# Two-layer metaformer: the channel stage keeps raw tokens and applies the second norm after the fetch

## The chip, the cores and the metric

One core of one Trainium2 chip runs the whole program. The metric is the device time of one execution in microseconds (us). Engines are named as in the profile: PE is TensorE, PEld its weight loads, DVE is VectorE, ACT is ScalarE, POOL is GpSimd and SP is the queue from which most DMAs are issued (SPq in a row).

## The reference, cut to what matters

The input is `x` of 32 images, 128 channels, 64 by 64. Layer 0 is a Hermite-polynomial mix of channels and a recurrence over tokens; it is not touched. Layer 1, which the change is in, is:

```python
x = x + L1_conv_ref(ln_c(x), kernel)          # 4x4 blur of every channel, on the normed x
t = to_tokens(x)                              # (image, 4096 tokens, 128 channels)
n = ln_t(t)                                   # mean and variance over the channels of a token
logits = einsum('bsd,ed->bse', n, gate_w) + gate_b        # 64 experts
probs = softmax(logits, axis=1)               # over the 4096 tokens
vals, idx = top_k(probs, 8)                   # per image and expert
pooled = einsum('bked,bke->bed', n[idx], vals)            # weighted sum of 8 normed tokens
out = ffn_of_expert(pooled)
t = t + scatter(out * vals at idx)
```

`ln_c` and `ln_t` are the same formula with eps 1e-6 and 1e-5: `(v - mean) / sqrt(var + eps)` over the 128 channels of one position.

## The kernel before, in words

The program runs five stages one after the other (`run_phases`, each engine waits for all at each border): A is the Hermite layer, B the recurrence, C the **channel stage** (blur, second norm, gates, top 8, pooling), D the experts, E the spreading of the outputs. The change lies in C: `sync_c`, `tensor_c`, `scalar_c`, `gpsimd_c` and `vector_c`, one function for each queue.

Stage C works on tiles of 128 channels by 512 tokens, 8 tiles to an image, two images (a pair) side by side: even tiles are of the pair's first image, odd ones of its second. There are 256 tiles, so 256 steps, 16 (`PT`) to a pair, 16 pairs. `pipeline_c` writes out the order of every queue by hand: in step c each engine calls its own `step`, which works at different offsets: c+6 adds the y of layer 0, c+4 takes the moments of the first norm and writes `blur_in`, c does the blur, c-2 has the tokens of the second norm. m is c mod 16; the pair before the current one goes through its selection at fixed m. Within a queue all is in order, and semaphores tie the queues together.

What a step does before the change, by queue:

- **POOL**, `scale_and_shift` twice (L1123 to L1129), for the token moments of c-2 and the channel moments of c+4: add eps (4 columns), minus the mean, a power of -1/2 on 4 columns (L1127), the shift. Then `x_ring += y` for tile c+6 (L1153, 128x512). At m = 6 (`GATHER_AT`) eight indirect DMAs fetch the chosen token rows (L1163).
- **PE**: at odd m four transposes of `logits_tm` (`turn_logits`), four of x3 of c-2 and four of x2 of c+4 (all L996), the blur against a band matrix (L1036, its transposes' output normalised in between by ACT), and the gates of c-2: four products with 128 tokens stationary and the 64 gates moving (L1048), which leave logits with tokens on the partitions.
- **DVE**, `token_moments` for c-2 and c+4 (L1196, L1204), the blur added to x (L1257), every second step the gate products of a pair of tiles times `root_t` into `logits_tm` (L1283), and the selection: part_top (L1273), top (L1211), `max_index` at m = 4 (L1218), `match_replace` at m = 6 (L1224), four masks at m = 7 to 10 (L1232), the weighted sum of eight rows at m = 11 (L1244, L1248), and pooled at m = 12 (L1294).
- **ACT**: the turned logits to SBUF with the bias (L1090), four normalising copies of x3 into `tokens` (L1064), four of x2 into `blur_in` (L1064), and two exponentials at m = 4 (L1074).
- **SP**: x3 out (L951), x1 in for c+8 (L923), once in a pair, at m = 0, the next pair's y in two DMAs of 2 MB (L930), tokens out (L971), prob out at m = 12 (L978).

The waits that tie PE to the step before the last are these two, in `tensor_c`:

```python
wait_c(pe, tokens_ready, r, n - 2)        # n = c - 2, ahead of the x3 transposes
wait_c(pe, blur_in_ready, r, n - 2)       # n = c + 4, ahead of the x2 transposes
```

Stage A (not touched) holds two patterns that the change uses in C: `by_place` transposes (every fourth token, L558), and a norm factor that goes to memory in 16-byte pieces (`rstd_dram`, L492) and comes back as a line on all partitions (`rstd_rows`, L497).

Of the kernel before, what the change touches and what calls it, by code (L numbers as in the profile page):

```python
# [21 lines left out]
ALU = mybir.AluOpType  # L22
# [3 lines left out]
P = 128  # L26
# [25 lines left out]
def metaformer(nc, x, herm_w, ffn_w, ffn_v, gamma, beta, blur, gate_w, gate_b, w1, w2, out, scratch):  # L52
# [5 lines left out]
    TOK = 512  # L58
# [10 lines left out]
    x1_dram, wx_dram, y_dram, x3_dram, prob_dram, expert_dram, *token_dram, rstd_dram = scratch  # L69

    ctx = ExitStack()
    with ctx:
# [212 lines left out]
        mom_c = sb("mom_c", [P, 2, SUB, 2], scope=scope_c)  # L285
        root_c = sb("root_c", [P, 2, SUB], scope=scope_c)
        eps_sum_c = sb("eps_sum_c", [P, 2, SUB], scope=scope_c)
# [4 lines left out]
        mom_t = sb("mom_t", [P, 2, SUB, 2], scope=scope_c)  # L292
        root_t = sb("root_t", [P, 2, 2, SUB], scope=scope_c)
        eps_sum_t = sb("eps_sum_t", [P, 2, SUB], scope=scope_c)
        minus_t = sb("minus_t", [P, 2, SUB], scope=scope_c)
        shift_t = sb("shift_t", [P, 2, SUB], scope=scope_c)
        tokens = sb("tokens", [P, 4, SUB, P], scope=scope_c)
        logits_tm = sb("logits_tm", [P, 4, SUB, 2, E], scope=scope_c)
# [4 lines left out]
        minus_max = sb("minus_max", [P, 1], scope=scope_c)  # L303
        exp_sum = sb("exp_sum", [P, 3], scope=scope_c)
# [5 lines left out]
        chosen_rows = sb("chosen_rows", [P, 8, P], scope=scope_c)  # L310
        pool_sum = sb("pool_sum", [P, 2, P], scope=scope_c)
# [15 lines left out]
        root_c_ready = sem("root_c_ready")  # L327
# [8 lines left out]
        root_t_ready = sem("root_t_ready")  # L336
        shift_t_ready = sem("shift_t_ready")
        tokens_ready = sem("tokens_ready")
        gated = sem("gated")
        logits_tm_ready = sem("logits_tm_ready")  # L340
        logits_turned = sem("logits_turned")
# [37 lines left out]
        def coming_pair(r, c):  # L379

            m = c % PT
            pair = 2 * r + c // PT - (1 if m < 4 else 0)
            return (pair if not isinstance(r, int) or 0 <= pair < PAIRS else None), m
# [25 lines left out]
        bias1_loaded = sem("bias1_loaded")  # L409
# [15 lines left out]
        outputs_ready = sem("outputs_ready")  # L425
# [480 lines left out]
        def sync_c(sp):  # L906
# [18 lines left out]
            def load_y(r, pair):  # L925
                for img in range(2):
                    b = 2 * pair + img
                    src = (y_dram[b, :, :] if isinstance(r, int)
                           else y_dram[bass.ds(4 * r + b, 1), :, :].rearrange("a p n -> p (a n)"))
                    sp.dma_start(y_ring[:, b % 4, :], src).then_inc(y_loaded[b % 4], 16)  # L930
# [3 lines left out]
            load_y(0, 0)  # L934
# [4 lines left out]
            def token_rows(c):  # L939

                part = slice((c % 2 * IMG_TILES + c % PT // 2) * TOK, (c % 2 * IMG_TILES + c % PT // 2 + 1) * TOK)
                return token_dram[c // PT % 2][part, :].rearrange("(s p) d -> p s d", p=P)

            def step(r, c, has):
                if has(0):
# [5 lines left out]
                    sp.dma_start(at(x3_dram, r, c), x_ring[:, c % PT, :]).then_inc(x3_stored[c % 4], 16)  # L951
                if has(8) and c >= 0:
# [5 lines left out]
                if has(PT) and c % PT == 0 and c >= 0:  # L958

                    if not isinstance(r, int) or c:  # L960
                        wait_c(sp, x2_ready, r, c - 1)
                        sp.sem_inc(passed, 1)
                    load_y(r, c // PT + 1)
                if has(-4):
# [4 lines left out]
                    wait_c(sp, tokens_ready, r, n)  # L969
# [15 lines left out]
        def tensor_c(pe):  # L985
# [13 lines left out]
            def step(r, c, has):  # L999
                coming, m = coming_pair(r, c)  # L1000
                pair, _ = pair_of(r, c)

                def turn_logits(q):
                    pe.wait_ge(logits_tm_ready, 8 * coming + q + 1)

                    if q == 4 and pair is not None:
                        pe.wait_ge(pooled_ready, 2 * pair + 2)
                    elif not isinstance(coming, int) or 8 * coming + q:
                        pe.wait_ge(logits_ready, 8 * coming + q)
                    turn(p_turned, logits_tm[:, q % 4, :, :, :].rearrange("p s i e -> p (s i e)"), logits_turned)  # L1010
# [30 lines left out]
                if has(-2):  # L1041

                    n = c - 2
                    if n % 2 == 0:
                        wait(pe, logits_tm_ready, r, n // 2 - 1, unroll=PT)
                    out = p_gates.rearrange("p (s i e) -> p s i e", s=SUB, i=2)
                    for s in range(SUB):
# [492 lines left out]
```

## Time and profile before

| what | value |
|---|---|
| median of 3 runs | 5387.83 us (5381.35 to 5387.9) |
| profiled execution | 5399.58 us, span 5397.7 us |
| mean granted PE clock | 0.903 |
| busy in the span | PE 83%, DVE 76%, POOL 43%, ACT 34% |
| stage C, first to last x_ring add on POOL | 3100.7 to 4788.4 us |

The profile lists each engine's instructions with their starts. In a timeline row the columns are the start in us, the time until the end of the merged group in us, the engine, the line, the operation, output and inputs with partitions x elements, a count, and in brackets how long the engine had been idle before and what ended that. Operations on one engine overlap a little, so what an operation takes of a queue is read from one start to the next. Granted clock 1.00 stands for 2.4 GHz, 0.50 for 1.2 GHz. A row of a stretch gives its start and end, its length, the busy time (and instructions) of PE, PEld, DVE, ACT and POOL, then the granted clock, the busy share of the DMA engines and what they moved in GB/s.

### The profile page before, as it was taken

What the parts mean: (1) busy time and instruction counts of PE and PEld (TensorE: products, weight loads), DVE (VectorE), ACT (ScalarE), POOL (GpSimd) and SP (SyncE); (2) the same over time, 40 slices, a digit from 0 to 9 for tenths busy, and PEclk for the clock granted to TensorE, in tenths of its full rate; (3) what the DMA queues carried; (4) which work ended last, traced back from release to release, by engine and by line L of the source; (5) the groups of instructions that cost most, each with busy time, mean ns of one, the idle gap of its engine ahead of it and who ended that gap; (6) DMA issues with size and microseconds to landing.
All of it is one profiled execution on the core that took longest, in us unless ns stands there. A gap on an engine that the chain in (4) does not pass through costs nothing. (4 is left out here: it accounts for less than half of the span.)

```text
span 5397.7 us, 79869 instructions
## 1 busy us (share of the span) xinstructions
PE 4500.9 (83%) x17745; PEld 2651.8 (49%) x17745; DVE 4083.7 (76%) x12816; ACT 1834.7 (34%) x4139; POOL 2305.7 (43%) x3490
## 2 busy tenths in 40 slices
PE   8999999999999999999788477677677777755777
PEld 4444444444444444444333166666566666642333
DVE  8999999999999999999777466676676667761443
ACT  2222222222222222222166355555455555540000
POOL 3333333333333333333200077777777777750000
PEclk9999999999999999999889688888888888877666
DMA  2333333333333333333399955555555555549899
GB/s 74 108 111 89 109 107 93 109 104 96 107 92 108 107 93 108 106 94 107 106 374 398 365 194 167 165 195 196 164 168 190 197 170 169 184 132 392 327 413 372
DMA packets 508306, 939.09 MB, mean 174 GB/s; under 512 B 68720, under 2 KB 202288, under 8 KB 491504
## 3 DMA queue, kind: packets, MB, share of 16 engines
q1 hardware_dynamic: 503280, 925.41, 51.6%
q0 software_dynamic: 4608, 9.45, 0.7%
q14 instruction: 319, 2.61, 0.2%
q8 instruction: 99, 1.62, 0.1%
HBM read 496.94 MB, written 437.78 MB: 173 GB/s over the span
## 5 line engine op out<-in xcount | busy, mean ns | idle before, releaser
L541 PE MATMUL psum<-basis,herm 128*128 128x512 f32 x4608 | 2148.1, 593 | 0.0
L541 PEld LDWEIGHTS psum<-basis,herm 128*128 128x128 f32 x4608 | 820.2, 191 | 738.3 <-issue 672.5
L697 DVE SCALAR_TENSOR_TENSOR basis<-z,basis 128x512 f32<-128x512 f32 x1792 | 1127.9, 676 | 0.0
L592 ACT ACTIVATE z<-psum 128x512 f32<-128x512 f32 x256 | 152.9, 597 | 1938.7 <-PE psum L527 1938.7
L618 POOL TENSOR_TENSOR var_eps<-moments,eps_t 128x4 f32<-128x4 f32 x256 | 140.9, 550 | 1340.7 <-DVE moments L675 891.5
L620 POOL TENSOR_TENSOR rstd<-var_eps,minus_half 128x4 f32<-128x4 f32 x512 | 680.3, 1329 | 40.2
L1036 PE MATMUL psum<-band,blur_in 128*128 128x320 f32 (+4 forms) x2944 | 660.4, 378 | 1.7 <-ACT blur_in L1064 1.7
L1064 ACT ACTIVATE tokens<-psum,shift_t,root_t 128x128 f32<-128x128 f32 x1024 | 386.3, 460 | 723.2 <-POOL shift_t L1129 585.2
L1036 PEld LDWEIGHTS psum<-band,blur_in 128*128 128x128 f32 x2944 | 541.1, 209 | 113.2 <-issue 18.3
L996 PE MATMUL psum<-ident,x_ring 128*128 128x128 f32 x2048 | 338.2, 305 | 233.3 <-ACT tokens L1064 109.6
L670 DVE BATCH_NORM_STATS2 sub_stats<-psum 128x6 f32<-128x128 f32 x2048 | 452.1, 283 | 3.2 <-PE psum L558 1.7
L1064 ACT ACTIVATE blur_in<-psum,shift_c,root_c 128x128 f32<-128x128 f32 x1024 | 386.8, 463 | 128.7 <-POOL shift_c L1129 114.0
L1048 PE MATMUL psum<-gates_c,x_ring 128*128 128x64 f32 x2048 | 284.7, 284 | 172.1 <-DVE logits_tm L1283 172.1
L1153 POOL TENSOR_TENSOR x_ring<-x_ring,y_ring 128x512 f32<-128x512 f32 x256 | 391.3, 1529 | 62.3 <-DMA x_ring<-x_dram 45.0
L1446 PE MATMUL psum<-prob_in,chosen 64*128 64x512 f32 x512 | 297.1, 863 | 144.6 <-DMA x_in<-x_dram 82.2
L996 PEld LDWEIGHTS psum<-ident,x_ring 128*128 128x128 f32 x2048 | 266.5, 160 | 267.0 <-POOL x_ring L1153 135.3
L583 ACT ACTIVATE z_tm<-psum,shift,rstd 128x128 f32<-128x128 f32 x1024 | 381.6, 452 | 18.7 <-DVE shift L683 18.7
L1048 PEld LDWEIGHTS psum<-gates_c,x_ring 128*128 128x128 f32 x2048 | 264.5, 201 | 176.6 <-DVE logits_tm L1283 176.6
L817 PE MATMUL psum<-chunk,v_t 128*128 128x512 f32 x624 | 290.8, 627 | 70.3 <-ACT chunk L879 36.2
L1476 DVE TENSOR_TENSOR x_in<-psum,x_in 128x512 f32<-128x512 f32 x256 | 168.5, 688 | 215.7 <-PE psum L1446 214.3
L840 DVE SCALAR_TENSOR_TENSOR chunk<-chunk,norm_a,psum 128x512 f32<-128x512 f32 x316 | 235.1, 747 | 118.7 <-DMA chunk<-wx_dram 46.2
L1127 POOL TENSOR_TENSOR root_c<-eps_sum_c,minus_half 128x4 f32<-128x4 f32 x256 | 280.5, 1096 | 22.1
(134 smaller groups left out, 5601.3 us busy)
## 6 DMA issues: line engine op xcount, KB each, us to landing
chunk<-wx_dram SPq DMA_DIRECT2D x40, 2048.0 KB, 19.6
x_in<-in_x_dram SPq DMA_DIRECT2D x256, 256.0 KB, 3.0
x_dram<-x SPq DMA_DIRECT2D x256, 256.0 KB, 2.1
rstd_rows<-rstd_dram SPq DMA_DIRECT2D x256, 256.0 KB, 3.6
wx_dram<-wx SPq DMA_DIRECT2D x32, 2048.0 KB, 6.6
y_dram<-chunk SPq DMA_DIRECT2D x32, 2048.0 KB, 18.8
x_ring<-x_dram SPq DMA_DIRECT2D x256, 256.0 KB, 3.0
y_ring<-y_dram SPq DMA_DIRECT2D x32, 2048.0 KB, 11.9
```

Of the source, the lines that this page charges most:

```text
L541: mm = pe.matmul(p_conv[c % 2][:], herm[:, k, :], basis[:, c % 2, k, :], start=(k == 0), stop=(k == DEG))
L583: ins = act.activation(dst[:, at], src[:, at], func, bias=bias[:, j:j + 1], scale=scale[:, j:j + 1])
L620: pool.tensor_tensor(result, added_eps[:, k, :], minus_half[:], ALU.pow).then_inc(ready, 1)
L670: ins = dve.bn_stats(parts[:, k, j, :], src[:, j * P:(j + 1) * P])
L697: dve.scalar_tensor_tensor(basis[:, k, d, :], z2[:, k, :], float(CENTRE[d]), basis[:, k, d - 2, :], ALU.subtract, ALU.mult).then_inc(basis ...
L817: pe.matmul(banks[k], v_t[:], before, start=True, stop=True).then_inc(product_done[k], 1)
L996: mm = pe.transpose(bank[:, j * P:(j + 1) * P], src[:, j * P:(j + 1) * P], ident[:])
L1036: mm = pe.matmul(p_blur[c % 2][:, lo - first:hi - first], blur_in[:, n % 8, s % SUB * P:(s % SUB + 1) * P], band_cols[:, lo - s * P + P:hi ...
L1048: mm = pe.matmul(out[:, s, n % 2, :], x_ring[:, n % PT, s * P:(s + 1) * P], gates_c[:], start=True, stop=True)
L1064: ins = act.activation(dst[:, at], src[:, at], ACT.Identity, bias=bias[:, j:j + 1], scale=scale[:, j:j + 1])
L1153: pool.tensor_tensor(x_rows, x_rows, y_rows, ALU.add).then_inc(x2_ready, 1)
L1446: pe.matmul(banks[t][:], chosen[half, c, :], prob_in[half, c, t * TOK:(t + 1) * TOK], start=True, stop=True).then_inc(spread, 1)
```

## The change

Tokens go to memory raw (as rows of 130 numbers: 128 channels, mean, variance), in an order that makes a partition's four tokens contiguous. The gates are the stationary operand and 512 tokens of x move, so logits come out with experts on the partitions and need no turn; the norm factor is multiplied in by DVE from `rows_c`, a line that goes through memory (`root_dram`). POOL takes one power over 8 columns for both norms of a step. Fetched rows get their norm on the fetched ones: POOL takes eight roots, DVE multiplies them into the weights and subtracts the weighted mean at the end. The gate bias moves into the exponent's bias. Each pair's y is loaded in eight parts for each image, at m = 0 to 7. The selection runs two steps later.

```diff
-        LOGITS_AT = {(2 * q + 5) % PT: q for q in range(IMG_TILES)}
+        LOGITS_AT = {(2 * q + 6) % PT: q for q in range(IMG_TILES)}
-        PART_TOP_AT = {10: 0, 14: 1, 0: 2, 3: 3}
-        MASK_AT = {7: 0, 8: 1, 9: 2, 10: 3}
-        TOP_AT, EXP_AT, PLACE_AT, MARK_AT, GATHER_AT, SUM_AT, POOLED_AT, STORE_AT = 3, 4, 4, 6, 6, 11, 12, 12
+        PART_TOP_AT = {9: 0, 13: 1, 1: 2, 5: 3}
+        MASK_AT = {9: 0, 10: 1, 11: 2, 12: 3}
+        TOP_AT, EXP_AT, PLACE_AT, MARK_AT, GATHER_AT, CHOSEN_AT, SUM_AT, POOLED_AT, STORE_AT = 5, 6, 6, 8, 8, 12, 13, 14, 14
...
@@ sync_c @@
-            def load_y(r, pair):
+            def load_y(r, pair, part):
+                at = slice(part * TOK, (part + 1) * TOK)
                 for img in range(2):
                     b = 2 * pair + img
...
+                    sp.dma_start(y_ring[:, b % 4, at], src).then_inc(y_loaded[b % 4], 16)
...
+                if has(-3) and c % 2 == 1:
+                    n = c - 3
+                    wait_c(sp, root_ready, r, n + 7)
+                    sp.sem_inc(passed, 1)
+                    sp.dma_start(root_dram[n // 2 % 2, :, :].rearrange("i (p s) -> p i s", p=P),
+                                 root[:, (n + 2) % 4:(n + 2) % 4 + 2, SUB:2 * SUB]).then_inc(root_stored, 16)
+                if has(-4) and c % 2 == 0:
+                    n = c - 4
+                    k = n // 2 % 2
+                    wait(sp, root_stored, r, n // 2, per=16, unroll=PT)
+                    sp.sem_inc(passed, 1)
+                    if not isinstance(r, int) or n >= 4:
+                        wait(sp, logits_ready, r, n // 2 - 2, unroll=PT)
+                        sp.sem_inc(passed, 1)
+                    for img in range(2):
+                        sp.dma_start(rows_c[img * E:(img + 1) * E, k, :], root_dram[k, img, :].partition_broadcast(E))\
+                          .then_inc(rows_c_loaded[k], 16)
...
-                if has(PT) and c % PT == 0 and c >= 0:
+                if has(PT - c % PT) and c % PT < IMG_TILES and c >= 0:
...
-                    load_y(r, c // PT + 1)
+                    load_y(r, c // PT + 1, c % PT)
...
@@ tensor_c @@
-                if coming is not None and m in LOGITS_AT:
-                    turn_logits(LOGITS_AT[m])
+                if has(-6) and c % 2 == 0:
+                    n = c - 6
+                    wait(pe, logits_ready, r, n // 2 - 1, unroll=PT)
+                    for img in range(2):
+                        wait_c(pe, x3_ready, r, n + img)
+                        pe.matmul(p_gates[img * E:(img + 1) * E, :], gates_c[:], x_ring[:, (n + img) % PT, :],
+                                  start=True, stop=True).then_inc(gated, 1)
...
-                    wait_c(pe, tokens_ready, r, n - 2)
-                    turn(p_x3[n % 2], x_ring[:, n % PT, :], x3_turned)
+                    wait_c(pe, tokens_ready, r, n - 2, per=2)
+                    by_place = x_ring[:, n % PT, :].rearrange("p (q j) -> p j q", j=SUB)
+                    for j in range(SUB):
+                        mm = pe.transpose(p_x3[n % 2][:, j * P:(j + 1) * P], by_place[:, j, :], ident[:])
...
-                    for s in range(SUB):
-                        mm = pe.matmul(out[:, s, n % 2, :], x_ring[:, n % PT, s * P:(s + 1) * P], gates_c[:],
-                                       start=True, stop=True)
-                    mm.then_inc(gated, 1)
...
@@ scalar_c @@
-                    wait_c(act, shift_t_ready, r, n)
-                    normalise(tokens[:, n % 4, :, :].rearrange("p s d -> p (s d)"), p_x3[n % 2],
-                              root_t[:, n // 2 % 2, n % 2, :], shift_t[:, k, :], tokens_ready)
+                    wait_c(act, parts_t_done, r, n)
+                    act.activation(tokens[:, n % 4, :, 0:P], p_x3[n % 2].rearrange("p (s d) -> p s d", s=SUB), ACT.Copy)\
+                       .then_inc(tokens_ready, 1)
...
+                if has(-2):
+                    n = c - 2
+                    wait_c(act, mom_t_ready, r, n)
+                    act.activation(tokens[:, n % 4, :, P:P + 2], mom[:, n % 2, SUB:2 * SUB, :], ACT.Copy)\
+                       .then_inc(tokens_ready, 1)
...
@@ gpsimd_c: one chain in place of two scale_and_shift @@
+                    if has(-2):
+                        wait_c(pool, mom_t_ready, r, c - 2)
+                    if has(4):
+                        wait_c(pool, mom_c_ready, r, c + 4)
+                    pool.tensor_tensor(var_sum[:, k, lo:hi], mom[:, k, lo:hi, 1], both_eps[:, lo:hi], ALU.add).then_inc(var_ready, 1)
+                    if has(4):
+                        pool.tensor_tensor(minus_c[:, k, :], mom[:, k, 0:SUB, 0], minus_one[:], ALU.mult).then_inc(minus_ready, 1)
...
+                    pool.tensor_tensor(root[:, c % 4, lo:hi], var_sum[:, k, lo:hi], half8[:, lo:hi], ALU.pow).then_inc(root_ready, 1)
...
+                        pool.tensor_tensor(shift_c[:, k, :], minus_c[:, k, :], root[:, c % 4, 0:SUB], ALU.mult)\
...
+                if pair is not None and m == CHOSEN_AT:
+                    alone(pool, rows_landed, 8 * 16 * (pair + 1))
+                    pool.tensor_tensor(chosen_var[:], chosen_rows[:, :, P + 1], eps_t8[:], ALU.add).then_inc(chosen_step, 1)
+                    pool.wait_ge(chosen_step, 2 * pair + 1)
+                    pool.tensor_tensor(chosen_root[:], chosen_var[:], half8[:], ALU.pow).then_inc(chosen_step, 1)
...
@@ vector_c, SUM_AT @@
+                    alone(dve, chosen_step, 2 * pair + 2)
+                    dve.tensor_tensor(weight[:], weight[:], chosen_root[:], ALU.mult).then_inc(weight_scaled, 1)
...
+                    dve.tensor_scalar(pool_out[:], pool_sum[:, 1, 0:P], pool_sum[:, 1, P:P + 1], None, ALU.subtract)\
+                       .then_inc(pool_step, 1)
...
@@ vector_c, every second step @@
-                    wait_c(dve, gated, r, n)
-                    wait_c(dve, root_t_ready, r, n, per=3)
-                    scale = root_t[:, n // 2 % 2, :, :].rearrange("p i s -> p s i").unsqueeze(3).to_broadcast([P, SUB, 2, E])
-                    dve.tensor_tensor(logits_tm[:, n // 2 % 4, :, :, :], p_gates.rearrange("p (s i e) -> p s i e", s=SUB, i=2),
-                                      scale, ALU.mult).then_inc(logits_tm_ready, 1)
+                    wait_c(dve, gated, r, n + 1)
+                    wait(dve, rows_c_loaded[n // 2 % 2], r, n // 4, per=32, unroll=PT // 2)
+                    dve.sem_inc(passed, 1)
+                    dve.tensor_tensor(logits[:, (c - 6) // PT % 2, q * TOK:(q + 1) * TOK], p_gates, rows_c[:, n // 2 % 2, :],
+                                      ALU.mult).then_inc(logits_ready, 1)
```

## Rows read from the trace of the kernel before

**Rows 1.** Busy time by engine: one pair, gather to gather; then three quiet steps.
```profile
3680.63:3787.21 106.58, 80.49 (x488) 70.81 (x487) 75.72 (x310) 56.78 (x142) 83.46 (x153) 0.85 0.56 183
...
3743.07:3757.70 14.63, 12.73 (x88) 11.07 (x86) 10.66 (x53) 6.69 (x18) 13.49 (x28) 1.00 0.84 308
```

**Rows 2.** Timeline of POOL, m = 2 of a pair and the next step's first instruction.
```profile
3752.82 0.21 POOL L1123 TENSOR_TENSOR eps_sum_t<-mom_t,eps_t 128x4 f32<-128x4 f32 x1
...
3753.32 1.02 POOL L1127 TENSOR_TENSOR root_t<-eps_sum_t,minus_half 128x4 f32<-128x4 f32 x1
...
3756.23 1.52 POOL L1153 TENSOR_TENSOR x_ring<-x_ring,y_ring 128x512 f32<-128x512 f32 x1
3757.70 0.20 POOL L1123 TENSOR_TENSOR eps_sum_t<-mom_t,eps_t 128x4 f32<-128x4 f32 x1
```

**Rows 3.** Timeline of POOL: steps' first instructions, m = 4, 5, 7, 11, 12, 15, 4; a stretched power.
```profile
3662.34 0.20 POOL L1123 TENSOR_TENSOR eps_sum_t<-mom_t,eps_t 128x4 f32<-128x4 f32 x1 [4.96 <-DVE mom_t L1204]
...
3670.73 0.20 POOL L1123 TENSOR_TENSOR eps_sum_t<-mom_t,eps_t 128x4 f32<-128x4 f32 x1 [3.52 <-DVE mom_t L1204]
...
3690.42 0.21 POOL L1123 TENSOR_TENSOR eps_sum_t<-mom_t,eps_t 128x4 f32<-128x4 f32 x1
...
3703.55 2.06 POOL L1127 TENSOR_TENSOR root_c<-eps_sum_c,minus_half 128x4 f32<-128x4 f32 x1
...
3713.37 0.20 POOL L1123 TENSOR_TENSOR eps_sum_t<-mom_t,eps_t 128x4 f32<-128x4 f32 x1
...
3721.36 0.20 POOL L1123 TENSOR_TENSOR eps_sum_t<-mom_t,eps_t 128x4 f32<-128x4 f32 x1 [3.02 <-DVE mom_t L1204]
...
3738.17 0.20 POOL L1123 TENSOR_TENSOR eps_sum_t<-mom_t,eps_t 128x4 f32<-128x4 f32 x1
...
3768.82 0.20 POOL L1123 TENSOR_TENSOR eps_sum_t<-mom_t,eps_t 128x4 f32<-128x4 f32 x1 [4.95 <-DVE mom_t L1204]
```

**Rows 4.** Who waited longest in stage C (3440 to 4760 us): total, times, longest.
```profile
ACT tokens L1064 <- DMA token_dram<-tokens: 108.3, 11, 11.6
```

**Rows 5.** DMA issues: line's names, count, KB each, median us to landing.
```profile
x_dram<-x SPq DMA_DIRECT2D x256, 256.0 KB, 2.1
rstd_rows<-rstd_dram SPq DMA_DIRECT2D x256, 256.0 KB, 3.6
...
y_ring<-y_dram SPq DMA_DIRECT2D x32, 2048.0 KB, 11.9
...
rstd_dram<-rstd SPq DMA_DIRECT2D x256, 2.0 KB, 2.7
```

**Rows 6.** The one power on 1 column in the trace: duration ns min/median/max.
```profile
L637 POOL TENSOR_TENSOR bn_tmp<-bn_tmp,minus_half x1: 547/547/547, 2689.2 to 2689.2; 128x1 f32<-128x1 f32 x1
```

**Rows 7.** Timeline of PE: a quiet step of stage C, from gates to gates.
```profile
3750.89 1.06 PE L1048 MATMUL psum<-gates_c,x_ring 128*128 128x64 f32 x8
3751.78 0.61 PE L996 MATMUL psum<-ident,logits_tm 128*128 128x128 f32 x4
3752.22 0.60 PE L996 MATMUL psum<-ident,x_ring 128*128 128x128 f32 x4
3753.07 0.63 PE L996 MATMUL psum<-ident,x_ring 128*128 128x128 f32 x4 [0.25 <-ACT blur_in L1064]
...
3755.76 1.06 PE L1048 MATMUL psum<-gates_c,x_ring 128*128 128x64 f32 x8
```

**Rows 8.** Timeline of PE in stage A: the strided transposes, and a 512-column product.
```profile
1500.45 0.63 PE L558 MATMUL psum<-ident,x 128*128 128x128 f32 x4
...
1504.79 1.02 PE L571 MATMUL psum<-x,w_c 128*128 128x512 f32 x2
```

**Rows 9.** Timeline of DVE: the first instructions of two steps that follow without a gap.
```profile
3750.09 0.88 DVE L1196 BATCH_NORM_STATS2 parts_t<-psum 128x6 f32<-128x128 f32 x4
...
3753.29 0.88 DVE L1196 BATCH_NORM_STATS2 parts_t<-psum 128x6 f32<-128x128 f32 x4
```

**Rows 10.** Timeline of ACT: the four copies into blur_in of a step.
```profile
3751.42 1.50 ACT L1064 ACTIVATE blur_in<-psum,shift_c,root_c 128x128 f32<-128x128 f32 x4
```

More of the change, by code:

```diff
@@ L291, in metaformer @@
         parts_t = sb("parts_t", [P, 2, SUB, 6], scope=scope_c)
[L292 to L298, printed above, removed]
+        ROW = P + 2
+        tokens = sb("tokens", [P, 4, SUB, ROW], scope=scope_c)
+        rows_c = sb("rows_c", [P, 2, TOK], scope=scope_c)
         logits = sb("logits", [P, 2, T], scope=scope_c)
@@ L999, in step @@
             def step(r, c, has):
[L1000 to L1010, printed above, removed]
-                if coming is not None and m in LOGITS_AT:
-                    turn_logits(LOGITS_AT[m])
+                pair, m = pair_of(r, c)
+                if has(-6) and c % 2 == 0:
[5 more added lines that the diff above has]
+                                  start=True, stop=True).then_inc(gated, 1)
                 if has(-2):
@@ L1058, in tensor_c @@
+                    pe.transpose(p_turned[:, 0:P], pool_out[:], ident[:]).then_inc(pool_turned, 1)
             pipeline_c(pe, step)
         def scalar_c(act):
-            def normalise(dst, src, scale, bias, done):
-                for j in range(SUB):
-                    at = slice(j * P, (j + 1) * P)
-                    ins = act.activation(dst[:, at], src[:, at], ACT.Identity, bias=bias[:, j:j + 1],
-                                         scale=scale[:, j:j + 1])
-                ins.then_inc(done, 1)
@@ new lines, in gpsimd_c @@
+            pool.wait_ge(diag_step, 8)
+            def step(r, c, has):
+                if has(-2) or has(4):
+                    k = c % 2
+                    lo, hi = (0 if has(4) else SUB), (2 * SUB if has(-2) else SUB)
+                    if has(-2):
[5 more added lines that the diff above has]
+                        pool.tensor_tensor(minus_c[:, k, :], mom[:, k, 0:SUB, 0], minus_one[:], ALU.mult).then_inc(minus_ready, 1)
+                    if has(0) and (not isinstance(r, int) or c >= 0):
+                        alone(pool, blur_in_ready, 2 * PT * r + c + 1)
+                    if not isinstance(r, int) or c >= 6:
+                        alone(pool, root_stored, 16 * (PT * r + (c - 4) // 2))
+                    wait_c(pool, var_ready, r, c + 4)
+                    pool.tensor_tensor(root[:, c % 4, lo:hi], var_sum[:, k, lo:hi], half8[:, lo:hi], ALU.pow).then_inc(root_ready, 1)
+                    if has(4):
+                        wait_c(pool, root_ready, r, c + 4)
+                        wait_c(pool, minus_ready, r, c + 4)
+                        wait_c(pool, blur_in_ready, r, c + 2)
+                        pool.tensor_tensor(shift_c[:, k, :], minus_c[:, k, :], root[:, c % 4, 0:SUB], ALU.mult)\
+                            .then_inc(shift_c_ready, 1)
@@ L1160, in step @@
                     if not isinstance(pair, int) or pair:
-                        alone(pool, pool_step, 8 * pair)
+                        alone(pool, pool_step, 9 * pair)
                     for k in range(8):
@@ L1191, in vector_c, with token_moments @@
             dve.wait_ge(masked, 4)
-            def token_moments(r, n, given, src, parts, parts_done, values, ready, used):
+            def token_moments(r, n, given, src, parts, parts_done, first, ready, used, back):
                 wait_c(dve, given, r, n)
@@ L1197, in token_moments @@
                 ins.then_inc(parts_done, 1)
-                wait_c(dve, used, r, n - 2)
+                for s, ahead, per in used:
+                    wait_c(dve, s, r, n - back + ahead, per=per)
                 if not isinstance(r, int) or n >= 2:
@@ L1203, in token_moments @@
                 for j in range(SUB):
-                    ins = dve.bn_aggr(values[:, n % 2, j, :], parts[:, n % 2, j, :])
+                    ins = dve.bn_aggr(mom[:, n % 2, first + j, :], parts[:, n % 2, j, :])
                 ins.then_inc(ready, 1)
```

158 lines of the change are left out of this document (73 added, 85 removed).

## The prediction

> **What bounds the kernel now.** I read the busy time by stretches first. One pair of stage C, from gather to gather, takes 106.58 us, and no engine is full in it: POOL is busy for 83.46, PE 80.49, DVE 75.72, ACT 56.78 [rows 1]. The reader is to see there that the bound changes within the pair. So I read POOL's timeline next. In a quiet step POOL has no gap: from its first instruction to the next step's it is 4.88 us, two powers of 1.02 and an add of 1.47 among them [rows 2], and four such steps in a row take 19.53 (3738.17 to 3757.70) [rows 2, 3]. In the other steps it waits for a lump. The sixteen steps add up to the pair: 8.39 at m = 4 (the index search on DVE), 19.69 for m = 5 and 6 (two quiet steps and a gather of 9.9), 22.95 for the four at m = 7 to 10 (masks on DVE; a power among them takes 2.06 in place of 1.02), 7.99 at m = 11 (the sum), 16.81 for m = 12 to 14, 19.53 for m = 15 to 2, and 11.12 at m = 3 [rows 2, 3]. The waits name the last: ACT stood 108.3 us, 11 times, before `tokens` until the token store had landed [rows 4], behind the y loads of 2 MB that take 11.9 us [rows 5].
>
> **The change part by part.**
>
> *y in parts.* At m = 3 the excess over a quiet step is 6.24 us a pair. The bytes stay; they come as 512 KB in each of eight steps. I take the 6.24 as gone; what DMA then has to carry is in a rival.
>
> *POOL's step.* One add, one minus, one power of 8 columns, one shift, the y add. From the first add to the power it is 0.50, the y add takes 1.47 (3756.23 to 3757.70), and of the 2.91 between the first power's start and the y add 2.04 are two powers; the rest is two shifts with their gaps and the other pair of small instructions, so I count 0.22 for a shift and its gap [rows 2]. No row has a power of 8 columns. Its ends are 1.02 (width costs nothing) and 2.04 (twice the 4 columns). The nearest rows are a power on 1 column at 0.547, DVE idle [rows 6], and 1.02 on 4 [rows 2]: 0.158 for a column, so 1.02 + 4 x 0.158 = 1.65. I take that. The step is 0.50 + 1.65 + 0.22 + 1.47 = 3.84, with the ends 3.21 and 4.23.
>
> The Trainium skill (GPSIMD Engine Reference, section 3.1) puts an elementwise operation at about 2.6 cycles for an element of a core, by which four more columns would cost some 9 ns; by the rule alone the sum below is that of the second rival. The rows speak against it for a power: 0.16 us a column.
>
> *PE's step.* From gates to gates a quiet step takes 4.87; 0.41 of it is a wait ahead of the x2 transposes (3752.22 + 0.44 to 3753.07), and 0.44 the turn of the logits (3751.78 to 3752.22), which goes: 4.02 [rows 7]. The transposes that take every fourth token are in stage A at 0.63 for four against 0.60 here, and a 512-column product there spans 1.02 against 1.06 for the eight records of the gates [rows 7, 8]. So the gates gain nothing by standing still, and PE's step is about 4.0, now in lumps: both tiles' gates ahead of the transposes of every even step.
>
> *DVE and ACT.* A DVE step is 3.20 [rows 9]. The logits multiply stays (other operands, half a step's share each); what is added is a few short instructions a pair. It no longer waits for POOL, but for a line from memory. ACT gives up three of four token copies and the logits copy; at 56.78 of 106.58 it was no bound [rows 1], and it ends a step with one more small copy, on which the next x3 transposes now wait.
>
> *The loop.* PE of step c waits for ACT of c-2. Once round is the two sets of transposes (0.9), DVE's moments (under 3.20), POOL up to the shift (0.50 + 1.65 + 0.22 = 2.37), ACT's four copies (1.50 [rows 10]) and its tail copy (about 0.3, an estimate from the 1.50 for four): 8.2 for two steps, 4.1 a step. POOL 3.84, PE 4.0 and the loop 4.1 lie close, and three queues that are nearly full do not run at the best of them. I take 4.4 for a quiet step, half way from 4.0 to today's 4.88; both are its ends.
>
> *SP.* It gains, every second step, a store of the roots (16-byte pieces) and two loads, and waits for that store behind the next x3. The x1 load and token store queue behind them; x1 is wanted by POOL two steps later, some 8.8 us against 3 to 4 us for such a load, so nothing waits in the forecast.
>
> *Moved selection.* The lumps keep their size and run two steps later. POOL gets a second power over 8 columns at m = 12 (0.50 + 1.65 + 0.08, about 2.2); the sum waits for it, and gets two short instructions (0.2).
>
> **The sum for a pair:** six quiet steps (m = 0 to 4, 7) 26.4; m = 5 with the top search 4.9; m = 6 the index search 8.4 as today; m = 8 3.84 + 9.9 = 13.8; m = 9 to 11 under masks 3 x (3.84 + 1.04) = 14.6; m = 12 4.88 + 2.2 = 7.1; m = 13 the sum 8.2; m = 14 and 15 the recovery 16.81 - 4.88 = 11.9. Together 95.3, against 106.6: 11.3 saved, in 16 pairs 181 us. At the end of the stage nothing covers the last pair's line through memory (2.7 + 3.6 [rows 5]) and its roots (2.2): 8.5 back. Profiled 5399.6 - 181 + 8.5 = 5227. The median of the runs lies 11.8 below the profiled execution, so **5215**.
>
> Unknown costs as ends: the power at 1.02 takes 0.63 from m = 8 to 11, twice that at 12, and lets quiet steps fall by 0.3, 5.6 a pair (5125); at 2.04 it adds 3 a pair (5263). Quiet steps at 4.0 give 5177, at 4.88 5261.
>
> **The rivals.**
>
> *The line through memory becomes the wait (slower).* Root on POOL in step c, store 2.7, SP's turn in c+1, loads 3.6, multiply on DVE at the end of c+3 [rows 5]. By medians that is some 10 us after POOL's step begins; three steps of 4.4 and a little give 13.6. If it is late, DVE stands at the multiply with the next moments behind it, PE at the gates with the transposes behind them. Ten steps of a pair then take a third of the chain: at 17.5 us they take 5.8, and the 12 us gained are lost; at 20 us 6.7, the pair some 116 and the run 5550. For it: a store of 2 KB takes longer than one of 256 KB (2.7 against 2.1 [rows 5]), and it shares the queues with y. Against it: the slack of 3.6 us, and DMA engines that are busy for 0.56 of the pair [rows 1].
>
> The Trainium skill (DMA: Bandwidth & Descriptors, Specifications) says that pieces under 512 B are written by read-modify-write. The 2.7 against 2.1 agree in sign; the price above doesn't use it.
>
> *A power of 8 costs what one of 4 costs:* 5125. For it only the rule above.
>
> *The loop and DMA keep the step.* Quiet steps stay at 4.88, and y costs half of what it did, since it isn't less: x1, x3 and tokens of 256 KB each, 512 KB of y and 128 of the line make 1.44 MB a step at m = 0 to 7, 328 GB/s at 4.4 us; today the quiet stretch, with a y burst in it, moves 308 with the DMA engines busy for 0.84 [rows 1]. Then the change doesn't do what it says with the y stall. The pair takes 95.3 + 2.9 + 3.1 = 101.3, the run 5311.
>
> **How the numbers follow.** Forecast 0.54, equal power 0.15, loop and DMA 0.25, line through memory 0.06. The first three are all faster by more than 0.2%, or 11 us, about what a measurement of this kernel can tell; some of the loop's tail reaches no change. That makes faster 0.90, same 0.04, slower 0.06. The range takes in the second rival and the third with a little beyond each: 5110 to 5325.
>
> **What would show it.** Right: POOL's power on 128x8 near 1.65 and quiet steps near 4.4 between first instructions; no wait of ACT for the token store of more than a few us in all; the pair near 95 from gather to gather; DVE's multiply hardly waiting for `rows_c`. Wrong: quiet steps at 4.9 with POOL idle (the loop or PE's clock), `rows_c` or `x_ring` DMAs among the longest waits, or POOL stopped at m = 12 and 13 for much more than the 2.2 and the sum.

## The result, and the profile after

| what | before | after |
|---|---|---|
| median | 5384.59 us (4 runs, 5380.91 to 5387.9) | 5221.48 us (4 runs, 5221.25 to 5227.39) |
| ratio | | 0.9708, 95% interval 0.9696 to 0.9719 |
| profiled execution | 5399.58 us | 5221.48 us |
| mean granted PE clock | 0.903 | 0.908 |

The change is faster by 163 us. The forecast was 5215, its range 5110 to 5325. The profiled execution before is 15 us above the median of its runs, the one after is its median, so the two profiles lie 178 us apart.

First the length of a pair, from POOL's timeline. These two rows of the kernel before are the first instruction of a gather, the second 13 pairs behind the first:

```profile
3245.93 1.20 POOL L1163 DMA_INDIRECT chosen_rows<-token_dram,row  x1 [0.18 <-issue]
...
4658.91 1.03 POOL L1163 DMA_INDIRECT chosen_rows<-token_dram,row  x1 [0.15 <-DMA token_dram<-tokens]
```

And POOL's timeline after: the same two gathers, and between them the first instruction of steps m = 8, 9, 12, 14, 0, 1, 5, 6, 7 and 8 of one pair and m = 0 of the next, with the power of m = 0.

```profile
3228.59 1.20 POOL L1170 DMA_INDIRECT chosen_rows<-token_dram,row  x1 [0.19 <-issue]
...
3810.66 0.20 POOL L1135 TENSOR_TENSOR var_sum<-mom,both_eps 128x8 f32<-128x8 f32 x1
...
3824.89 0.22 POOL L1135 TENSOR_TENSOR var_sum<-mom,both_eps 128x8 f32<-128x8 f32 x1
...
3840.33 0.20 POOL L1135 TENSOR_TENSOR var_sum<-mom,both_eps 128x8 f32<-128x8 f32 x1 [3.80 <-DVE mom L1217]
...
3854.81 0.20 POOL L1135 TENSOR_TENSOR var_sum<-mom,both_eps 128x8 f32<-128x8 f32 x1 [5.08 <-DVE mom L1217]
...
3862.82 0.20 POOL L1135 TENSOR_TENSOR var_sum<-mom,both_eps 128x8 f32<-128x8 f32 x1
...
3863.13 1.65 POOL L1143 TENSOR_TENSOR root<-var_sum,half 128x8 f32<-128x8 f32 x1
...
3866.66 0.20 POOL L1135 TENSOR_TENSOR var_sum<-mom,both_eps 128x8 f32<-128x8 f32 x1
...
3887.73 0.20 POOL L1135 TENSOR_TENSOR var_sum<-mom,both_eps 128x8 f32<-128x8 f32 x1 [1.22 <-DVE mom L1217]
...
3893.84 0.20 POOL L1135 TENSOR_TENSOR var_sum<-mom,both_eps 128x8 f32<-128x8 f32 x1 [2.39 <-DVE mom L1217]
...
3902.97 0.20 POOL L1135 TENSOR_TENSOR var_sum<-mom,both_eps 128x8 f32<-128x8 f32 x1 [5.42 <-DVE mom L1217]
...
3906.64 0.20 POOL L1135 TENSOR_TENSOR var_sum<-mom,both_eps 128x8 f32<-128x8 f32 x1
...
3963.18 0.20 POOL L1135 TENSOR_TENSOR var_sum<-mom,both_eps 128x8 f32<-128x8 f32 x1 [4.47 <-issue]
...
4492.28 1.02 POOL L1170 DMA_INDIRECT chosen_rows<-token_dram,row  x1 [0.16 <-issue]
```

A pair took 1412.98 / 13 = 108.69 us before and takes 1263.69 / 13 = 97.21 after: 11.5 saved, where the forecast had 11.3. The reader is to see the brackets too, which say how long POOL stood before an instruction. At m = 0, 1 and 9, and at the second m = 8, POOL has not waited; at m = 12, 14, 5, 6 and 7 it has waited for the moments of DVE. Set against the forecast's sum, the steps of this pair, of the next, and by the mean of the twelve pairs from 3321.46 to 4488.40 us are (us):

| steps | forecast | this pair | next pair | twelve pairs |
|---|---|---|---|---|
| six quiet, m = 0 to 4 and 7 | 26.4 | 28.6 | 27.3 | 28.1 |
| m = 5, top search | 4.9 | 6.1 | 5.1 | 6.0 |
| m = 6, index search | 8.4 | 9.1 | 9.1 | 9.4 |
| m = 8, gather | 13.8 | 14.2 | 14.4 | 14.2 |
| m = 9 to 11, masks | 14.6 | 15.4 | 15.4 | 14.7 |
| m = 12 | 7.1 | 5.6 | 5.6 | 5.6 |
| m = 13, sum | 8.2 | 8.9 | 8.9 | 8.9 |
| m = 14 and 15 | 11.9 | 8.0 | 12.2 | 10.4 |
| pair | 95.3 | 96.0 | 98.1 | 97.2 |

Busy time by stretches after (columns as in [rows 1]): this pair, eleven pairs, and m = 0 to 3.

```profile
3814.54:3910.52 95.98, 68.53 (x348) 52.98 (x347) 76.81 (x313) 38.07 (x101) 68.27 (x91) 0.89 0.70 224
3440.00:4500.00 1060.00, 760.32 (x3795) 586.59 (x3793) 841.36 (x3411) 423.27 (x1111) 750.28 (x982) 0.88 0.70 225
3862.82:3882.30 19.48, 15.64 (x80) 12.15 (x81) 13.71 (x71) 8.02 (x25) 14.57 (x21) 0.92 0.85 281
```

PE gave up 12 us of a pair and POOL 15 [rows 1]; DVE gave up nothing (76.81 against 75.72) and is now the fullest engine, at 0.80. The DMA engines rose from 0.56 to 0.70.

The waits after, 3440 to 4600 us: who waited for whom, us in total, times, longest. Above these rows stand ACT's wait for POOL's shift (402.5 us) and that of PEld for the same tail copy (L1105) as PE.

```profile
...
PE psum L1039 <- ACT tokens L1105: 272.5, 103, 10.8
POOL var_sum L1135 <- DVE mom L1217: 265.4, 120, 6.3
ACT tokens L1091 <- DMA token_dram<-tokens: 204.1, 73, 6.2
...
DVE logits L1308 <- DMA rows_c<-root_dram: 9.1, 8, 1.7
```

The wait for the token store did not go: where it was 11 waits of up to 11.6 [rows 4], it is 73 of up to 6.2, in a shorter stretch. It reaches POOL by way of PE and DVE (timelines): ACT's copy of the tokens of m = 2 stands for a store, PE's transposes of m = 4 for ACT's tail copy behind it, DVE's moments for PE, and POOL's first instruction of m = 4 for DVE.

```profile
3876.47 0.60 ACT L1091 ACTIVATE tokens<-psum 128x512 f32<-128x512 f32 x1 [4.59 <-DMA token_dram<-tokens]
...
3878.62 0.85 PE L1039 MATMUL psum<-ident,x_ring 128*128 128x128 f32 x4 [2.27 <-ACT tokens L1105]
...
3879.51 0.89 DVE L1208 BATCH_NORM_STATS2 parts_t<-psum 128x6 f32<-128x128 f32 x4 [2.85 <-PE psum L1039]
...
3882.30 0.20 POOL L1135 TENSOR_TENSOR var_sum<-mom,both_eps 128x8 f32<-128x8 f32 x1 [2.43 <-DVE mom L1217]
```

The line through memory, the rival on the slow side, is next to nothing. The transfers (KB each, median us to landing) follow, first of the kernel before, 3440 to 4760 us, then of the one after, 3440 to 4600. All three that both kernels make land later.

```profile
x_dram<-x_ring SPq DMA_DIRECT2D x197, 256.0 KB, 2.0
x_ring<-x_dram SPq DMA_DIRECT2D x197, 256.0 KB, 3.0
token_dram<-tokens SPq DMA_DIRECT2D x196, 256.0 KB, 3.3
```

```profile
token_dram<-tokens SPq DMA_DIRECT2D x192, 260.0 KB, 4.6
x_dram<-x_ring SPq DMA_DIRECT2D x192, 256.0 KB, 5.0
x_ring<-x_dram SPq DMA_DIRECT2D x190, 256.0 KB, 4.0
```

At the end of the stage DVE stands for the last line and the last roots, as the forecast said (timeline of DVE after). Of the 9.67 us only 2.1 are the roots: before them stands the gather, for which DVE waited 7.53 us in the kernel before too.

```profile
4643.78 0.69 DVE L1308 TENSOR_TENSOR logits<-psum,rows_c 128x512 f32<-128x512 f32 x1 [5.37 <-DMA rows_c<-root_dram]
...
4670.42 0.17 DVE L1260 TENSOR_TENSOR weight<-weight,chosen_root 128x8 f32<-128x8 f32 x1 [9.67 <-POOL chosen_root L1177]
```

From the last x add of stage C to the first load of D it was 64.7 us (4788.4 to 4853.1) and is 76.3 (4599.0 to 4675.3): 11.6 given back, of which the line and the roots are 5.4 and 2.1; the rest was not traced. First to last x add went from 1687.7 to 1498.8, 188.9 less. Together 177.3 of the 178.1 between the two profiled executions.

### The profile page after: what moved, and what is told of

It is laid out like the page before. It is cut to its first block and busy times, and to the rows that moved or that the text cites. A ratio compares the mean times of both kernels' runs of the same rounds, so it can differ in the third digit from the quotient of the medians.

```text
span 5219.6 us, 76282 instructions
## 1 busy us (share of the span) xinstructions
PE 4365.1 (84%) x15697; PEld 2414.3 (46%) x15697; DVE 4103.1 (79%) x12864; ACT 1535.9 (29%) x3499; POOL 2079.6 (40%) x2514
## 5 line engine op out<-in xcount | busy, mean ns | idle before, releaser
L1058 PE MATMUL psum<-band,blur_in 128*128 128x320 f32 (+4 forms) x2944 | 675.6, 384 | 0.0
L1058 PEld LDWEIGHTS psum<-band,blur_in 128*128 128x128 f32 x2944 | 551.7, 213 | 116.5 <-issue 24.9
L1099 ACT ACTIVATE blur_in<-psum,shift_c,root 128x128 f32<-128x128 f32 x1024 | 385.3, 459 | 583.8 <-POOL shift_c L1148 578.1
L1039 PE MATMUL psum<-ident,x_ring 128*128 128x128 f32 x1024 | 207.8, 332 | 347.8 <-ACT tokens L1105 347.2
L1143 POOL TENSOR_TENSOR root<-var_sum,half 128x8 f32<-128x8 f32 (+1 forms) x262 | 424.6, 1621 | 0.8
L1160 POOL TENSOR_TENSOR x_ring<-x_ring,y_ring 128x512 f32<-128x512 f32 x256 | 390.8, 1527 | 28.6 <-DMA y_ring<-y_dram 16.7
L1039 PEld LDWEIGHTS psum<-ident,x_ring 128*128 128x128 f32 x1024 | 154.8, 213 | 464.7 <-ACT tokens L1105 400.3
L1208 DVE BATCH_NORM_STATS2 parts_t<-psum 128x6 f32<-128x128 f32 x1024 | 226.0, 283 | 142.4 <-PE psum L1039 120.2
L697 DVE TENSOR_TENSOR basis<-psum,basis 128x512 f32<-128x512 f32 x256 | 176.7, 690 | 128.4 <-ACT basis L598 128.4
L1471 PEld LDWEIGHTS psum<-prob_in,chosen 64*128 64x128 f32 x512 | 127.2, 276 | 313.2 <-issue 293.3
```

What stands on the lines that cost most here:

```text
L1039: mm = pe.transpose(p_x3[n % 2][:, j * P:(j + 1) * P], by_place[:, j, :], ident[:])
L1058: mm = pe.matmul(p_blur[c % 2][:, lo - first:hi - first], blur_in[:, n % 8, s % SUB * P:(s % SUB + 1) * P], band_cols[:, lo - s * P + P:hi ...
L1099: ins = act.activation(blur_in[:, n % 8, at], p_x2[n % 2][:, at], ACT.Identity, bias=shift_c[:, n % 2, j:j + 1], scale=root[:, c % 4, j:j ...
L1143: pool.tensor_tensor(root[:, c % 4, lo:hi], var_sum[:, k, lo:hi], half8[:, lo:hi], ALU.pow).then_inc(root_ready, 1)
L1160: pool.tensor_tensor(x_rows, x_rows, y_rows, ALU.add).then_inc(x2_ready, 1)
L1471: pe.matmul(banks[t][:], chosen[half, c, :], prob_in[half, c, t * TOK:(t + 1) * TOK], start=True, stop=True).then_inc(spread, 1)
```

## The experiments

My theory: y in parts is worth about 100 us, the rest some 70; the steps that hold no lump are set by POOL, PE and the loop together. The rivals: POOL alone, or the transfers. All ratios are to the kernel before, run on the same chip; differences to the change are taken to its 5221.48 us.

**The y split alone, in the kernel before.**

```diff
-            def load_y(r, pair):
+            def load_y(r, pair, part):
+                at = slice(part * TOK, (part + 1) * TOK)
...
-                if has(PT) and c % PT == 0 and c >= 0:
+                if has(PT - c % PT) and c % PT < IMG_TILES and c >= 0:
...
-                    load_y(r, c // PT + 1)
+                    load_y(r, c // PT + 1, c % PT)
```

> The kernel before with one part of the change: y comes in eight parts for each image at m = 0 to 7. The forecast counted 6.24 us a pair for the y stall and took it as gone: 16 x 6.24 = 100 us, so about 5285. The rival (the bytes stay, so the stall comes back as token stores that land late over several steps): a gain of 0 to 50 us, 5335 to 5385.

Measured: 5276.83 us, ratio 0.9802 [0.9785, 0.9818], 106.6 less than before's 5383.45, or 6.7 a pair for the forecast's 6.24. The step at m = 3, in the trace before 11.1 to 14.8 us and 13.0 by the mean of thirteen pairs (3300 to 4700 us), is 5.0 to 5.1 in all pairs of this kernel.

**The change without the split.** The edit is the one above, backwards: two loads of 2 MB at m = 0.

> The changed kernel with y whole again, two loads of 2 MB at m = 0. If the split is worth its 6.24 us a pair: 5221 + 100 = 5320. If the split only spread the wait (in the changed kernel ACT stands 204 us before token stores in twelve pairs, 17 a pair, where it stood 108 before): within 30 us of 5221.

Measured: 5333.1, ratio 0.9905 [0.9888, 0.9921]. That is 112 above the change and 50 below before: with the first run, which lies 55 above the change, y is worth 107 to 112 and the rest 50 to 55. Timeline of this kernel at m = 3, ACT and then POOL:

```profile
3844.83 0.60 ACT L1089 ACTIVATE tokens<-psum 128x512 f32<-128x512 f32 x1 [13.07 <-DMA token_dram<-tokens]
...
3845.70 1.52 POOL L1158 TENSOR_TENSOR x_ring<-x_ring,y_ring 128x512 f32<-128x512 f32 x1 [6.58 <-DMA x_ring<-x_dram]
```

The burst of y holds up a token store and an x load here as it did before the change. Whether 112 is more than 107 can't be told from runs that spread over 10 us.

**Two powers of 4 columns in place of one of 8.**

```diff
-                    pool.tensor_tensor(root[:, c % 4, lo:hi], var_sum[:, k, lo:hi], half8[:, lo:hi], ALU.pow).then_inc(root_ready, 1)
...
+                        pool.tensor_tensor(root[:, c % 4, 0:SUB], var_sum[:, k, 0:SUB], half8[:, 0:SUB], ALU.pow)
+                        pool.tensor_tensor(root[:, c % 4, SUB:hi], var_sum[:, k, SUB:hi], half8[:, SUB:hi], ALU.pow).then_inc(root_ready, 1)
```

> The changed kernel with two powers of 4 columns in place of one of 8: POOL's step is 2 x 1.02 + 0.08 - 1.65 = 0.45 us longer. If POOL sets the steps in which it has no idle time (about half of the sixteen): 3 to 4 us a pair, 50 to 65 us, 5270 to 5285. If PE, the loop or the DMA queues set the steps: under 15 us.

Measured: 5241.76, ratio 0.9734 [0.9718, 0.975], 20 above the change. POOL's timeline there, first instructions of two steps without a wait:

```profile
3872.34 0.20 POOL L1135 TENSOR_TENSOR var_sum<-mom,both_eps 128x8 f32<-128x8 f32 x1
...
3872.64 1.01 POOL L1144 TENSOR_TENSOR root<-var_sum,half 128x4 f32<-128x4 f32 x1
3873.63 1.00 POOL L1145 TENSOR_TENSOR root<-var_sum,half 128x4 f32<-128x4 f32 x1
...
3876.34 0.20 POOL L1135 TENSOR_TENSOR var_sum<-mom,both_eps 128x8 f32<-128x8 f32 x1
```

Two powers take 2.0 for 1.65, so 256 steps that all hung on POOL would have given 256 x 0.35 = 90. By this measure POOL sets about a quarter of the steps. The measured value lies between those of the two theories.

**The token store ahead of the other work of SP's step.** In the change it is SP's last DMA of a step but for prob.

```diff
                     sp.dma_start(at(x3_dram, r, c), x_ring[:, c % PT, :]).then_inc(x3_stored[c % 4], 16)
+                if has(-4):
+                    n = c - 4
...
+                    sp.dma_start(token_rows(n), tokens[:, n % 4, :, :]).then_inc(token_stored[n % 4], 16)
                 if has(-3) and c % 2 == 1:
```

> The changed kernel with the token store moved ahead in SP's step, behind the x3 store and before the root store and the loads of rows, x1 and y, which take some 3 us to issue. If the wait of ACT for the token store sets the steps at m = 1 to 5 (they take 4.4 to 6.1 where POOL alone would take 3.7): those steps fall by about 1 us each, 4 to 6 us a pair, so 5125 to 5160. If these steps are held by the DMA engines' load or by another wait: within 15 us of 5221.

Measured: 5207.37, ratio 0.9678 [0.9662, 0.9694], 14 less than the change, within the 15 of the second theory. ACT's wait for the token store halved (194.6 to 96.8 us, 3440 to 4500), but POOL now waits for x1 (42.8 us, 42 times) and DVE more for the line (36.3): whatever stands last in the queue is late. The wait moved.

**y over 13 steps.** The sixteen loads of a pair go to m = 11 to 15 and 0 to 7: two a step at m = 11 to 13, one after that.

```diff
+            Y_AT = {11: (0, 2), 12: (2, 4), 13: (4, 6), 14: (6, 7), 15: (7, 8),
+                    0: (8, 9), 1: (9, 10), 2: (10, 11), 3: (11, 12), 4: (12, 13), 5: (13, 14), 6: (14, 15), 7: (15, 16)}
...
-                    load_y(r, c // PT + 1, c % PT)
+                        for k in range(*Y_AT[c % PT]):
+                            load_y(r, 2 * (c // PT + ahead) + k % 2, k // 2)
```

> The changed kernel with a pair's sixteen y loads of 256 KB spread over thirteen steps (two a step at m = 11 to 13, one at m = 14, 15 and 0 to 7) in place of two a step at m = 0 to 7. If the load of the DMA engines at m = 1 to 5 (busy for 0.85 of that stretch, 281 GB/s) makes the token stores land late and so sets those steps: they fall from 4.4 to 6.1 us to about 4.4, some 5 us a pair, 5130 to 5160. If those steps are held by a wait other than DMA (the loop, the selection): within 15 us of 5221.

Measured: 5184.16, ratio 0.9629 [0.9613, 0.9645], 37 less than the change, or 2.3 a pair. The transfers of m = 0 to 7 did hold the steps, but for a part only: neither theory's number.

**Both together, the best kernel of this study.** The two edits above in one kernel.

> As the kernel before it, with the token store also ahead of the loads in SP's step. If both act on the same wait, the second adds little: 5120 to 5160, at most 15 us below the y spread alone. If they are separate waits, the gains add: 14 us below it or more.

Measured: **5173.03**, ratio 0.9602 [0.9586, 0.9618]: 48 below the change and 11 below the y spread alone, where the token store first gave 14 by itself: by the letter the first theory, but 11 and 14 are too close to tell the two apart. The wait for the token store is down to a third, and what ACT and POOL wait for is mostly compute (waits, 3440 to 4500 us). PE's wait for ACT's tail copy, 254.2 us in the change, is still 227.5.

```profile
POOL var_sum L1138 <- DVE mom L1220: 195.8, 96, 5.4
ACT tokens L1094 <- DVE parts_t L1211: 91.8, 35, 3.9
ACT tokens L1094 <- DMA token_dram<-tokens: 68.8, 35, 3.7
```

**The gather in four parts, two indirect DMAs a step at m = 8 to 11.** After the gather PE's clock is low in the change (timeline of PE, then the busy time of that stretch; clock 0.52, near the 1.2 GHz level):

```profile
3828.84 1.13 PE L1039 MATMUL psum<-ident,x_ring 128*128 128x128 f32 x4 [8.63 <-ACT tokens L1105]
...
3830.62 4.42 PE L1058 MATMUL psum<-band,blur_in 128*128 128x128 f32 x12
```

```profile
3828.80:3835.00 6.20, 6.16 (x22) 5.10 (x22) 2.43 (x16) 2.67 (x7) 5.57 (x9) 0.52 0.84 248
```

```diff
-                    for k in range(8):
+                if pair is not None and GATHER_AT <= m < GATHER_AT + 4:
+                    for k in range(2 * (m - GATHER_AT), 2 * (m - GATHER_AT) + 2):
```

> The changed kernel with the eight gathers of a pair issued two a step at m = 8 to 11 in place of eight at m = 8. POOL issues as many, some 10 us a pair. If the lump matters because PE stands for 8.6 us, drops to the lower clock (granted 0.52 after it) and then takes 4.4 us for a blur that takes 2.4: the steps m = 8 to 11, 29.7 us in all, fall by 3 to 5 us, 5140 to 5175. If POOL's own time sets these steps, nothing is gained: within 15 us of 5221.

Measured: 5242.92, ratio 0.9737 [0.9721, 0.9754], 21 above the change. The clock over m = 8 to 11 is higher, 0.89 for 0.77 (busy time of these four steps, the change first, then this kernel):

```profile
3810.66:3840.33 29.67, 20.77 (x98) 16.64 (x99) 22.09 (x80) 9.51 (x27) 22.77 (x30) 0.77 0.59 170
```

```profile
3817.89:3846.58 28.69, 19.48 (x99) 15.61 (x100) 24.46 (x87) 9.27 (x27) 24.73 (x30) 0.89 0.65 185
```

In this pair the four steps are 1.0 us shorter, but over twelve pairs they take 29.9 for 28.9, m = 12 takes 6.5 for 5.6, m = 13 8.1 for 8.9, and the other ten steps 53.9 for 53.8: the loss sits in m = 8 to 12. At m = 12 the last rows now come late: POOL stands for them 0.9 us a pair (9.5 us, 11 times, 3440 to 4500 us), and DVE for their roots, a wait that the change does not have in that stretch:

```profile
DVE weight L1261 <- POOL chosen_root L1178: 32.6, 11, 3.5
```

So the edit did two things, a higher clock and later rows. My theory that the slow clock after the gather costs the pair 3 to 5 us is not borne out, but this run does not show that it costs nothing. What makes m = 8 to 11 longer is open; DVE is busy for 24.46 us of them where it was for 22.09.

**All three edits (spread y, token store first, gather in four).**

> y over thirteen steps, the token store first and the gathers in four together. If the y spread and the gathers act in different steps of the pair (m = 0 to 5, and m = 8 to 11), their gains add: 5221 less both differences, within 15 us. If one engine's whole time (DVE with 76.8 of 96 us busy) sets the pair, the sum falls short by more than 20 us.

Measured: 5210.27, ratio 0.967 [0.9654, 0.9686], 37 above the best kernel. The gains (48 less, 21 more) add up to 5194; the run is 16 above that, between the two theories. The gather in parts is a loss there too, and again DVE stands for the roots (46.9 us, 11 times, 3440 to 4500 us).

**The second image's gates behind the blur.** In the change the two gate products follow each other; here the transposes and the blur stand between.

```diff
-                    for img in range(2):
+                    for img in range(1):
...
+                if has(-6) and c % 2 == 0:
+                    n = c - 6
+                    wait_c(pe, x3_ready, r, n + 1)
+                    pe.matmul(p_gates[E:2 * E, :], gates_c[:], x_ring[:, (n + 1) % PT, :],
+                              start=True, stop=True).then_inc(gated, 1)
```

> The changed kernel with the gates of the second image behind the blur of the step instead of right behind those of the first. In the changed kernel the two products, 64 columns each, take 1.01 us together where the forecast counted 0.86 each. If they run side by side only when they follow each other: each spans about 1.02 alone and PE's two steps grow by 0.7 to 0.85 us; where PE sets a step that is up to 6 us a pair, but PE is busy for 68.5 of 96 us, so 0 to 40 us, 5221 to 5260. If one product of 512 columns simply takes half of what stage A shows: each spans about 0.6 and nothing moves, within 10 us of 5221.

Measured: 5238.72, ratio 0.9728 [0.9711, 0.9744], 17 above the change. Timeline of PE, the change first and this kernel second:

```profile
3864.10 2.17 PE L1058 MATMUL psum<-band,blur_in 128*128 128x256 f32 x10
3866.20 1.08 PE L1031 MATMUL psum<-x_ring,gates_c 128*64 128x512 f32 x4
3867.21 0.75 PE L1039 MATMUL psum<-ident,x_ring 128*128 128x128 f32 x4
3867.79 0.60 PE L1020 MATMUL psum<-ident,x_ring 128*128 128x128 f32 x4
3868.23 2.39 PE L1058 MATMUL psum<-band,blur_in 128*128 128x128 f32 x12
```

```profile
3870.01 1.07 PE L1031 MATMUL psum<-x_ring,gates_c 128*64 128x512 f32 x2 [0.59 <-DVE logits L1313]
...
3875.91 1.07 PE L1066 MATMUL psum<-x_ring,gates_c 128*64 128x512 f32 x2
```

Four records (two products) span 1.08 when they follow each other, and two records (one product) span 1.07 when they are apart. Two products with 64 stationary columns each, which end on different halves of the output partitions, run side by side. Over 3440 to 4500 us they keep PE busy for 95.5 us when together and for 93.3 and 92.2 when apart. That is 90 us more for some 87 pairs of products, 1.0 for each; the run lost 17 us over 128 pairs, 0.13 for each: PE sets few steps too. Even these 17 need not be PE's time, since DVE's multiply now waits for the second product (17.2 us, 37 times, where the change has no such wait).

**Spread y, and ACT issues the token store in place of SP.**

```diff
+                if has(-2):
+                    n = c - 2
...
+                    act.dma_start(token_rows(n), tokens[:, n % 4, :, :]).then_inc(token_stored[n % 4], 16)
```

> y over thirteen steps, and the token store issued by ACT right behind its tail copy in place of SP two steps later. If the remaining waits of ACT for token stores (69 us in eleven pairs with the store first in SP's step) still set steps: 10 to 30 us below that kernel's 5173. If the steps at m = 1 to 5 are now held by other waits, the store's time no longer matters: within 10 us of 5173, or some 5 to 10 us above for the issue time on ACT (0.35 us a step).

Measured: 5182.2, ratio 0.9628 [0.9611, 0.9644]: as with y spread alone, 9 above the best, with runs of 5174 to 5187 against 5170 to 5178. ACT's wait for the store is gone, and POOL's wait for x1 is there (timeline of POOL at m = 1 and 2, then the busy time around it):

```profile
3848.01 1.54 POOL L1162 TENSOR_TENSOR x_ring<-x_ring,y_ring 128x512 f32<-128x512 f32 x1 [1.43 <-DMA x_ring<-x_dram]
...
3853.69 1.53 POOL L1162 TENSOR_TENSOR x_ring<-x_ring,y_ring 128x512 f32<-128x512 f32 x1 [1.95 <-DMA x_ring<-x_dram]
```

```profile
3845.00:3866.00 21.00, 16.90 (x98) 13.19 (x99) 15.57 (x75) 9.31 (x25) 15.84 (x21) 1.00 0.94 286
```

The DMA engines are busy for 0.94 of this stretch. Another queue gained nothing here, where the engines behind the queues are full.

## Why the prediction was right

The time is 6.5 us from the forecast, and the saving of a pair 0.2 (11.5 against 11.3). Not every step of the sum was that good, and part of the closeness is luck: over twelve pairs m = 0 to 7 take 3.8 more than forecast, and m = 12, 14 and 15 take 3.0 less.

*y in parts: right, and a little low.* 6.24 a pair was forecast, 6.7 measured alone. The 6.24 came from one pair, whose 11.12 at m = 3 is the shortest of the thirteen. The rival that half of it would stay as crowding was half right in its mechanism: the crowding is there (DMA engines at 0.85 in m = 0 to 3, the token store late 73 times), and spreading y further gives 2.3 a pair.

*The rest of the change: oversized.* Forecast 181 - 100 - 8.5 = 72.5, measured 50 to 55. This and y are the two errors of size, and they cancel in part. How the 50 to 55 divide among the raw tokens, the gates and the power was not measured, except that two powers in place of one cost 20.

*POOL's step: right.* The power on 8 columns takes 1.65, as drawn from 1 and 4 columns, and steps without a wait take 3.67 to 3.84 (forecast 3.84). So the rival of an equal power fell. With it fell, for this operation, the rule of the Trainium skill (GPSIMD Engine Reference, section 3.1): the trace does not agree with some 9 ns for four more columns, an estimate from that page's 2.6 cycles, since they cost 0.63 us.

*PE's step: wrong in "the gates gain nothing by standing still".* They do, since the two images' products run side by side: from the rows above a step is half of 1.01, 0.58 and 0.44 for the transposes, and for the blur 2.10 with 10 records (the first and last tiles of an image) or 2.39 with 12 (the other six of eight): 3.6 or 3.9. The forecast's 4.0 is of a step with 12. The strided transposes were dearer (0.58 from start to start, 0.44 for the plain ones).

*The quiet steps: 4.4 was too short for m = 1 to 5.* Six took 28.6 and 27.3 for 26.4. The step that failed is the one on SP: "so nothing waits in the forecast". It asked when x1 is wanted and not when the token store must have landed: ACT writes into a tile whose store of four steps earlier must be out, and that store is SP's last work of a step. "No wait of ACT for the token store of more than a few us in all" became 204 us. Moving it up gained 14 us and made x1 late, spreading y gained 37, so the time that the transfers take counts for more than their order. With both edits the six quiet steps still take 27.1 by the mean of twelve pairs, so not all of the excess is the store's. A longer ring of token tiles, which would take the wait away, was not tried.

*The lumps.* The index search and the sum cost 0.7 more each; m = 12 cost 1.5 less, since the second power adds 1.9 to a step of 3.7 and no longer to the old 4.88; m = 14 and 15 cost 3.9 less in one pair and came out as forecast in the other. That agreement is luck: the pairs differ by the border of the written-out loop, where POOL stands for 4.47 us "<-issue" ahead of m = 0, and not by the recovery that the forecast counted. Every second pair is 4 to 5 us longer at m = 14 and 15.

*The pair taken as measure.* Of the two kinds of pair, the 106.58 of [rows 1] is the short one; the mean is 108.69. The forecast pair of 95.3 is short by 1.9 of the mean after as well, and the difference hides both.

*The end of the stage:* 11.6 given back for 8.5. *From profile to median:* 11.8 was taken off; the profiled execution after is itself the median, so that the 5227 of the sum would have come out 5.6 high in place of 6.5 low. The 11.5 of a pair is by the profiles too; by the medians, which lie 15 us less apart, it would be some 10.6, an estimate (11.5 less 15 / 16).

*The slow rival fell:* DVE stood 9.1 us for the line in 1160 us. Its slack of 3.6 us was enough, although the store of the roots landed in a median of 4.2 in place of 2.7.

## What to carry to other kernels

Split a burst that holds up a stage's other transfers, and then spread its parts over all steps with room, not only over half of them; moving a late transfer up in its queue can make the next one late, as it did here. Price a pair over many pairs when the loop is written out for several rounds, as single ones differ by the border. When an edit moves work to a later step, look at who needs its result, as with the roots behind the split gather. When three engines and a loop are within 10% of each other, a known cost added to one (here 0.35 us a step) tells how many steps it really sets.

## What the runs showed of the hardware that was not expected

- Two products of 512 columns with 64 stationary columns each span 1.08 us when they follow each other, one alone 1.07. The Trainium skill (TensorEngine Tiling (Array Packing), Tiling Modes) lists 128 rows by 64 columns as two independent tiles; the trace agrees, without any setting for it in the kernel.
- A power on POOL costs by the column: 0.547, 1.02 and 1.65 us for 1, 4 and 8 columns of 128 partitions, 0.158 each.
- The same 256 KB store of x landed after a median of 2.0 us in the kernel before (DMA engines at 0.56 in a pair [rows 1]) and after 5.0 with them at 0.70; part of that is the order in the queue, which was not told apart.
- After 8.63 us without work PE ran at a granted clock of 0.52 and the blur took 4.42 us in place of 2.39; with the gather in parts the clock over m = 8 to 11 was 0.89 for 0.77, and these steps were no shorter by their mean.
